# An audio tower on one core: the expert gates spread over partitions by DMA instead of by TensorE

## The chip, the cores and the metric

One core of a Trainium2 chip runs the whole kernel. The metric is device time in microseconds (us) of that core, the median of several executions. PE is TensorE, DVE is VectorE, ACT is ScalarE, POOL is GpSimd, SP is the sync engine that issues the DMAs.

## The reference

Input x is (64, 375, 16). It is cut into 45 patches for each of 64 sequences, embedded into 64 features, and then goes through two blocks, each of an attention and an expert layer with residuals. Only the last layer matters for the change. For each token, with x of 64 features:

```python
h = relu(einsum('baf,efh->ebah', x, eW1) + eb1)      # 4 experts, 64 -> 128
h = relu(einsum('ebah,ehg->ebag', h, eW2) + eb2)     # 128 -> 64
o = einsum('ebag,ego->ebao', h, eW3) + eb3           # 64 -> 64
shared = relu(relu(x @ sW1 + sb1) @ sW2 + sb2) @ sW3 + sb3
gates = softmax(x @ gW + gb); topv, topi = top_k(gates, 2); topw = softmax(topv)
out = shared + sum over the two chosen experts of topw * o
```

So each token has four gates, of which two are not zero. A gate may be applied ahead of the third layer, as gate * relu(second layer), if the bias eb3 is gated apart.

## The kernel before

The 64 sequences are two halves of 32. Half 0 lies on partitions 0 to 63 (features on partitions) and half 1 on 64 to 127. The tokens are cut into CHUNKS = 4 chunks of 8 sequences a half, CW = 360 columns. Chunks 0 and 1 are gate group 0, chunks 2 and 3 are group 1. Every step is a small function of a chunk, and for each engine the order in which the steps run is written out by hand as a long list of calls (PE from line 715, ACT from 1070, POOL from 1301, DVE from 1713). The eight PSUM banks are given out by a table, `psum_plan`: each bank lists the tiles that it holds one after another. `claim` waits until the tile before has been emptied; `arrived` waits until a tile is full; `evacuated` waits until it has been emptied. Every engine works strictly in the order of its list, so a wait holds all that is behind it.

The last expert layer, for chunk c, with i from 0 to 3 (half i // 2, pair of experts i % 2):

- DVE computes the gates of a group on token partitions, in a chain of 24 small steps from `gate_bias` to `weights`. One of them waits for ACT's `gate_exponent` and one for `gap_tanh` or `gap_exp`. `gates_hi` (L1679) and `gates_lo` (L1684) write each gate as a sum of two fp32r parts into `gp`, twice (for rows 0 to 63 and rows 64 to 127).
- PE's `gate_rows` (L634) multiplies `gp` with an identity, three matmuls a chunk, so that gates lie on rows. `gates_out` copies the tile into `gT` (ACT L1053 or DVE L1689). `gate_spread` (L669) multiplies a selector `gsel` with `gT`, one fp32r matmul for each (c, i), and so copies one gate over 64 partitions and another over the other 64, in PSUM.
- PE's `expert_first` (L647, L650) is six matmuls of fp32r for an expert and a chunk, `expert_out` brings both halves to SBUF with bias and relu (DVE L1697 or ACT L1061). `expert_second` (L661) fills tile ("e2", c, i); ACT's `second_out` (L1068) takes it to SBUF with bias `eb2` and relu.
- DVE's `gated` (L1705) multiplies the spread gates in PSUM with that, giving `ge`. `expert_third` (L687) multiplies with eW3 into ("fin", c), after `shared_third` (L677, L680) has put the gated eb3 and the shared layer there. `finish` (L1710) adds the residual and SP stores the chunk (L297).

Elsewhere in the kernel: `keep_busy` (L695) is 4 matmuls on a tile of zeros, whose result nobody reads, between the last `weigh` and `bn_average` of the first attention. `router_bias` (L461) puts the router's bias into PSUM, one matmul a chunk. A matmul of fp32 stands in the trace as two, one of fp32r as one.

Of the kernel before, what the change touches and what calls it, by code (L numbers as in the profile page):

```python
# [50 lines left out]
    ("eW3", 2 * D), ("eB3", P), ("gsel", HALVES * 2 * P),  # L51
# [14 lines left out]
def psum_plan():  # L66

    held = [  # L70
# [28 lines left out]
        1), ("hid", 0, 7), ("hid", 2, 4), ("hid", 2, 5), ("k1", 0), ("q2", 0), ("hid", 3, 2), ("st", 0), ("ret", 1),  # L99
        ("cen3", 3), ("e1", 0, 2, 1), ("k1", 3), ("e1", 1, 1, 1), ("e2", 0, 2), ("e2", 1, 3), ("e1", 2, 1, 0), ("e1", 2,  # L100
        2, 0), ("g", 0, 3), ("g", 3, 2)],
    ]
    plan = {}
    for b, tiles in enumerate(held):
        released = 0
        for use, tile in enumerate(tiles):
            plan[tile] = (b, use, released, tiles[use - 1] if use else None)
            released += not tile[0].endswith("+")
    return plan


def audio_tower_kernel(nc, xblk, wpack, out):
    plan = psum_plan()
    each = range(CHUNKS)
    with ExitStack() as ctx:
# [53 lines left out]
        b3s = sb("b3s", P, dt=F32R)  # L169
        router_bs = sb("router_bs", HALVES * NE, dt=F32R)  # L170
# [3 lines left out]
        e2 = sb("e2", 2, 4, CW)  # L174
# [9 lines left out]
        gp = sb("gp", CHUNKS, NT, P, dt=F32R)  # L184

        hl, x3, xk = q, x2, e2[:, 0]
# [100 lines left out]
        def _(sp):  # L287
# [7 lines left out]
            for c in each:  # L295
                evacuated(sp, ("fin", c))
                sp.dma_start(out[:, c], res[:, c, :]).then_inc(out_stored, 16)  # L297
# [1761 lines left out]
```

## Time and profile before

| | us |
|---|---|
| median of 3 runs | 138.04 (137.99 to 139.95) |
| the profiled execution, its own time | 137.98 |
| its span, first to last instruction | 136.2 |

The time of an execution holds 1.8 us that lie around the span. In the profile a busy share of PE is of the time that its matmuls take with pipelined ends, which are modelled. The chain of waits is followed back from the last instruction; each of its pieces gives the start and how long that piece stood on the chain. The granted clock of TensorE was 1.00 throughout, that is, 2.4 GHz.

### The profile page before, as it was taken

How to read it: one execution, taken by the hardware profiler on the slowest of the kernel's cores; microseconds unless marked ns; L12 is line 12 of the kernel's file. 1: busy time of each engine (PE TensorE's matmuls, PEld its weight loads, DVE VectorE, ACT ScalarE, POOL GpSimd, SP SyncE). 2: the span in 40 equal slices, each digit the busy share in tenths (PEclk: the TensorE clock that was granted, in tenths of full speed). 3: DMA queues.
4: the chain of work that ended last, by engine and by line, in shares of the span. 5: the costliest groups of instructions: out<-in, count | busy, mean ns of one | idle time of the engine just before them, and what ended most of it. 6: DMA issues, size and time to landing. Idle time of an engine off the chain costs nothing.

```text
span 136.2 us, 3833 instructions
## 1 busy us (share of the span) xinstructions
PE 131.4 (96%) x1514; PEld 80.8 (59%) x1514; DVE 91.1 (67%) x237; ACT 84.8 (62%) x174; POOL 29.8 (22%) x45
## 2 busy tenths in 40 slices
PE   6999999999999999999999999999999999999991
PEld 6644666898555875554665533657654676446550
DVE  0105777999449985545685526899993999857662
ACT  3048886546579534528999058999997788136010
POOL 5000066999915202260000002200000400000000
PEclk9999999999999999999999999999999999999999
DMA  4999000000000000000000000000000000000113
GB/s 124 316 427 442 34 0 5 0 5 5 2 2 0 5 0 5 0 0 0 0 5 0 5 0 7 0 5 0 5 2 5 0 0 5 0 0 2 54 54 108
DMA packets 1601, 5.55 MB, mean 41 GB/s; under 512 B 176, under 2 KB 816, under 8 KB 1456
## 3 DMA queue, kind: packets, MB, share of 16 engines
q1 hardware_dynamic: 1584, 5.31, 10.5%
q8 instruction: 12, 0.20, 0.6%
q14 instruction: 5, 0.04, 0.1%
HBM read 4.57 MB, written 0.74 MB: 39 GB/s over the span
## 4 chain that ended last, share of the span: by engine, by line
PE 88%; DMA 4%; ACT 3%; DVE 1%; SPq 1%; issue 1%
PE psum L515 8%; PE psum L368 8%; PE psum L661 8%; PE psum L647 5%; PE psum L495 5%; PE psum L687 4%; DMA X<-xblk 4%; PE psum L527 3%; PE psum L327 3%; PE psum L402 3%; PE psum L505 3%; PE psum L669 2%; PE psum L680 2%; PE psum L454 2%; PE psum L345 2%; PE psum L624 2%
## 5 line engine op out<-in xcount | busy, mean ns | idle before, releaser
L1068 ACT ACTIVATE e<-psum,W 128x360 f32<-128x360 f32 x16 | 8.5, 558 | 9.1 <-PE psum L661 9.1
L661 PE MATMUL psum<-hid,W 128*64 128x360 f32 x64 | 13.6, 477 | 0.0
L1294 POOL TENSOR_TENSOR xl<-x,xh 128x360 fp32r<-128x360 f32 x4 | 3.5, 886 | 45.4 <-DVE xh L1492 45.1
L368 PE MATMUL psum<-sq,W 128*128 128x360 f32 x32 | 12.7, 487 | 0.2 <-ACT sq L937 0.2
L1515 DVE TENSOR_SCALAR hid<-psum 128x360 f32<-128x360 f32 x17 | 8.6, 528 | 5.9 <-PE psum L505 5.9
L515 PE MATMUL psum<-hid,W 128*64 128x360 f32 x64 | 12.3, 485 | 0.0
L943 ACT ACTIVATE rstd<-psum,eps 128x360 f32<-128x360 f32 x20 | 11.2, 558 | 1.8 <-PE psum L368 1.3
L937 ACT ACTIVATE sq<-psum 128x360 f32<-128x360 f32 x16 | 7.5, 467 | 7.1 <-PE psum L345 4.9
L1705 DVE TENSOR_TENSOR ge<-psum,e 128x360 f32<-128x360 f32 x16 | 7.8, 527 | 6.0 <-PE psum L669 3.6
L1697 DVE TENSOR_SCALAR hid<-psum,W 128x360 f32<-128x360 f32 x21 | 11.6, 583 | 0.4 <-PE psum L650 0.4
L1385 DVE TENSOR_TENSOR x<-psum,rstd 128x360 f32<-128x360 f32 x16 | 8.4, 530 | 4.1 <-ACT rstd L947 3.9
L947 ACT ACTIVATE rstd<-rstd 128x360 f32<-128x360 f32 x20 | 10.0, 503 | 0.4
L1011 ACT ACTIVATE hid<-psum 128x360 f32<-128x360 f32 x15 | 6.6, 472 | 5.7 <-PE psum L505 5.7
L647 PE MATMUL psum<-xh,e1s 64*128 64x360 f32 x64 | 8.8, 352 | 0.0
L495 PE MATMUL psum<-xh,w1s 64*128 64x360 f32 x64 | 8.4, 340 | 0.0
L1281 POOL TENSOR_SCALAR e<-x 128x360 f32<-128x360 f32 x4 | 4.5, 1113 | 16.9 <-DVE x L1385 16.8
L368 PEld LDWEIGHTS psum<-sq,W 128*128 128x128 f32 x32 | 5.4, 188 | 4.3 <-issue 1.9
L687 PE MATMUL psum<-ge,W 128*64 128x360 f32 x32 | 7.8, 472 | 0.0
L1375 DVE SCALAR_TENSOR_TENSOR z<-psum,tokW_centred,rstd 128x360 f32<-128x360 f32 x4 | 2.4, 592 | 7.7 <-ACT rstd L947 7.6
L661 PEld LDWEIGHTS psum<-hid,W 128*64 128x64 f32 x64 | 4.6, 136 | 4.1 <-issue 2.9
L647 PEld LDWEIGHTS psum<-xh,e1s 64*128 64x128 f32 x64 | 5.4, 185 | 2.4 <-issue 2.1
L1288 POOL TENSOR_TENSOR xl<-x,xh 128x360 fp32r<-128x360 f32 x4 | 3.5, 886 | 15.0 <-ACT xh L998 15.0
(212 smaller groups left out, 304.1 us busy)
## 6 DMA issues: line engine op xcount, KB each, us to landing
W<-wpack SPq DMA_DIRECT2D x1, 2410.0 KB, 11.8
X<-xblk SPq DMA_DIRECT2D x4, 368.0 KB, 5.3
out<-X SPq DMA_DIRECT2D x4, 180.0 KB, 1.9
W<-wpack SPq DMA_DIRECT2D x1, 387.0 KB, 6.5
W<-wpack SPq DMA_DIRECT2D x1, 193.5 KB, 2.4
```

The costliest lines, as they stand in the source:

```text
L368: mm(ps(t), w("mean"), sq[:, c, :], start=True, stop=True).then_inc(full(t), 1)
L495: mm(ps(pair[h]), w1s[half[h], i, m, :], xh[half[h], c, :], start=(i == 0), stop=False)
L515: last = mm(ps(t, half[h]), w("W2", m * D, D), hid[:, c % 2, h * MT + m, :], start=False, stop=(m == MT - 1))
L647: mm(ps(pair[h]), e1s[half[h], i, x * P:(x + 1) * P], x4h[half[h], c, :], start=(i == 0), stop=False)
L661: last = mm(ps(t, half[j]), w("eW2", x * D, D), hid[:, c % 2, h * EX + x, :], start=True, stop=True)
L687: last = mm(ps(t, half[1 - h]), w("eW3", pair * D, D), ge[:, c % 2, i, :], start=False, stop=(pair == 1))
L943: f(rstd[:, c, :], ps(t), ACT.Ln, bias=eps[:, 0:1]).then_inc(free(t), 1)
L947: f(rstd[:, c, :], rstd[:, c, :], ACT.Exp, scale=-0.5).then_inc(rstd_ready[i], 1)
L1068: f(e2[:, c % 2, i, :], ps(t), ACT.Relu, bias=w("eb2", i % 2, 1)).then_inc(free(t), 1)
L1385: tt(by_batch(dst[:, c, 0:CW]) if i > 1 else xa[:, c, :, 0:TOK], by_batch(ps(t)), by_batch(rstd[:, c, :]), ALU.mult).then_inc(free(t), 1)
L1515: ts(hid[:, c % 2, i, :], ps(t), 0.0, None, ALU.max).then_inc(free(t), 1)
L1697: ts(hid[:, c % 2, h * EX + x, :], ps(t), w("eb1", x, 1), 0.0, ALU.add, ALU.max).then_inc(free(t), 1)
```

## The change

1. `gate_spread` and ACT's `second_out` are called no more. The gates are spread by SP, with two DMAs for each (c, i), 32 in all. Each reads eight rows of SBUF (eight copies of one gate, on partitions 64 + 2i + j, and every eighth after it) and writes each of them to eight of 64 partitions of `gsp`. To have the eight copies there, `gates_hi` and `gates_lo` write eight copies each, the low part of these into a second tensor `gp2`, and `gate_rows` adds the two in PSUM. `gate_rows_out` (ACT, all four) copies the upper 64 rows to SBUF in fp32 for the DMAs; `gates_out` (now DVE, all four) waits for it.
2. `gated` reads the second layer straight from PSUM: max(psum, -eb2) * gate. That is (relu(psum + eb2) - eb2) * gate, and the missing eb2 * gate goes into the third bias: `third_bias` (PE, 8 matmuls of 16 columns by 64) computes eW3^T eb2 once, `third_bias_out` (DVE) adds it to eb3, and POOL splits the sum (`split_third_bias`).
3. `keep_busy` is gone. `centre_early(0)` and `router_bias(1)` stand ahead of `bn_average`, `third_bias` and `router_bias(0)` behind it among the `centre_early`. The PSUM table and the order of all five lists are new, with steps moved between DVE and ACT.

```diff
 @block.sync
+            def spread_gates(c, i):
+                sp.wait_ge(rows_ready[c], 1)
+                if c >= 2:
+                    evacuated(sp, ("e2", c - 2, i))
+                for j in range(2):
+                    copies = q[D + 2 * i + j:P:8, c, 0:CW].rearrange("p (o n) -> p o n", o=1)
+                    sp.dma_start(gsp[half[j], c % 2, i, :], copies.broadcast_to([8, D // 8, CW]))\
+                        .then_inc(spread[c][i], 16)
+            spread_gates(0, 0)
...
+            spread_gates(3, 3)
+            store(0)
...
 def gate_rows(c):
-                pe.wait_ge(gp_ready[c // 2], 1)
+                pe.wait_ge(gp_ready[c // 2], 2 if c < SENT else 1)
...
+                    last = mm(at, gp[:, c, u, :], columns, start=True, stop=(c >= SENT))
+                    if c < SENT:
+                        last = mm(at, gp2[:, c, u, :], columns, start=False, stop=True)
+            def third_bias():
...
+                for h in range(HALVES):
+                    for pair in range(2):
+                        for r in (0, D // 2):
+                            last = mm(b[r:r + 2 * HALVES * EX, D * (1 - h):D * (2 - h)],
+                                      w("eb2s", (pair * 2 + h) * 2 * HALVES * EX, 2 * HALVES * EX),
+                                      w("eW3", pair * D, D), start=(pair == 0), stop=(pair == 1))
-            keep_busy(("cen2", 1), 4)
+            centre_early(0)
+            router_bias(1)
             bn_average()
-            centre_early(0)
             centre_early(1)
+            third_bias()
             centre_early(2)
+            router_bias(0)
             centre_early(3)
 def gates_hi(g):
+                if 2 * g < SENT:
+                    copies, _ = gate_parts(g, 8)
+                    nc.vector.tensor_copy(parts[:, :, 8:16, :], copies).then_inc(gate_step[g], 1)
+                nc.vector.tensor_copy(parts[:, :, 0:8:4, :], gates).then_inc(gate_step[g], 1)
 def gates_lo(g):
+                if 2 * g < SENT:
...
+                    tt(sums[:, tiles, 8:16, :], copies, parts[:, :, 8:16, :], ALU.subtract).then_inc(gp_ready[g], 1)
+            def gate_rows_out(c):
+                t = ("gt", c)
+                arrived(act, t)
+                f(q[half[1], c, 0:CW], ps(t, half[1]), ACT.Copy).then_inc(rows_ready[c], 1)
 def gated(c, i):
-                t = ("g", c, i)
+                t = ("e2", c, i)
                 arrived(dve, t)
-                evacuated(dve, ("e2", c, i))
+                dve.wait_ge(spread[c][i], 32)
...
-                tt(ge[:, c % 2, i, :], ps(t), e2[:, c % 2, i, :], ALU.mult).then_inc(free(t), 1)
+                stt(out=ge[:, c % 2, i, :], in0=ps(t), scalar=least2[:, i % 2:i % 2 + 1], in1=gsp[:, c % 2, i, :],
+                    op0=ALU.max, op1=ALU.mult).then_inc(free(t), 1)
```

SENT is 4, so all chunks go by DMA. The new order of PE around the two groups' gates, and of DVE in the same stretch:

```python
# PE: gate_rows(0), centre(4, h3, 2), shared_second(1), variance_and_centre(4, 2, h3, 3), expert_second(0, 2),
#     variance(4, 3), gate_rows(1), shared_third(0), gate_logits(2), expert_second(0, 1), gate_logits(3),
#     expert_second(0, 3), shared_first(1), expert_third(0, 0), expert_second(1, 2), expert_third(0, 2),
#     expert_first(2, 0), shared_second(2), expert_first(2, 1), expert_first(2, 2), shared_third(1),
#     expert_third(0, 1), expert_second(1, 1), expert_third(0, 3), expert_second(2, 0), gate_rows(2), gate_rows(3),
#     then 12 expert_third, 8 expert_second, 5 expert_first, 1 shared_second, 2 shared_third
# DVE: gates_lo(0), add_h3(2), expert_out(0, 3, 1), add_h3(3), gates_out(0), s2_out(1, 0), gated(0, 0),
#     normalise(4, x4, 2), gates_out(1), normalise(4, x4, 3), gated(0, 2), then group 1's chain with
#     gated(0, 1), gated(0, 3), gated(1, 0), gated(1, 2) among it
```

## Rows read from the trace of the kernel before

**Rows 1.** The page: span, busy time and share of each engine.
```profile
span 136.2 us, 3833 instructions
PE 131.4 (96%) x1514; PEld 80.8 (59%) x1514; DVE 91.1 (67%) x237; ACT 84.8 (62%) x174; POOL 29.8 (22%) x45
```

**Rows 2.** The page: busy tenths in 40 slices of 3.4 us.
```profile
PE   6999999999999999999999999999999999999991
DVE  0105777999449985545685526899993999857662
```

**Rows 3.** Chain in order of time: start us, us on the chain, what. Gate matmuls.
```profile
105.00 0.36 PE psum L669
...
105.97 0.68 PE psum L669 x4
...
122.25 0.53 PE psum L669 x2
...
123.28 0.28 PE psum L634 x3
...
125.52 1.52 PE psum L669 x8
```

**Rows 4.** Chain in order of time, around the first attention's batch norm.
```profile
33.00 1.09 PE psum L695 x8
...
38.00 0.28 PE psum L461
...
44.10 0.64 PE psum L461 x3
```

**Rows 5.** Groups by line and form: busy us, mean ns | idle before.
```profile
L1068 ACT ACTIVATE e<-psum,W 128x360 f32<-128x360 f32 x16 | 8.5, 558 | 9.1 <-PE psum L661 9.1
...
L1705 DVE TENSOR_TENSOR ge<-psum,e 128x360 f32<-128x360 f32 x16 | 7.8, 527 | 6.0 <-PE psum L669 3.6 <-issue 1.2 <-PE psum L687 1.0
...
L1499 DVE TENSOR_TENSOR onehot<-first,lmx 128x384 bf16<-128x384 f32 x4 | 2.2, 554 | 0.1
...
L1492 DVE CAST xh<-x 128x360 fp32r<-128x360 f32 x3 | 1.0, 349 | 0.1
```

**Rows 6.** Timeline of VectorE: start us, us, what, idle before it and its releaser.
```profile
94.04 1.09 DVE L1532 SCALAR_TENSOR_TENSOR x<-x,W 128x360 f32<-128x360 f32 x2
...
105.40 0.53 DVE L1705 TENSOR_TENSOR ge<-psum,e 128x360 f32<-128x360 f32 x1 [1.69 <-PE psum L669]
...
114.19 0.21 DVE L1581 TENSOR_TENSOR ga<-ga,gs 128x48 f32<-128x48 f32 x1
114.44 0.20 DVE L1585 TENSOR_REDUCE gs<-ga 128x12 f32<-128x48 f32 x1
...
127.93 2.29 DVE L1705 TENSOR_TENSOR ge<-psum,e 128x360 f32<-128x360 f32 x5 [1.04 <-PE psum L687]
```

**Rows 7.** Chain in order of time: the steps of the last layer on TensorE.
```profile
109.42 0.53 PE psum L647 x4
...
115.03 0.76 PE psum L661 x4
...
127.80 0.36 PE psum L677
...
130.03 0.30 PE psum L687
...
131.23 2.11 PE psum L687 x13
```

**Rows 8.** The sync engine's timeline: DMA issues of the input.
```profile
1.17 1.85 SPq L291 DMA_DIRECT2D X<-xblk  x4
```

**Rows 9.** Instructions on the output tensor: duration ns min/median/max, first and last start.
```profile
L297 SPq DMA_DIRECT2D out<-X x4: 332/338/347, 125.6 to 134.0; - x4
```

**Rows 10.** The page: issues of DMA, KB each, median us from issue to landing.
```profile
out<-X SPq DMA_DIRECT2D x4, 180.0 KB, 1.9
```

**Rows 11.** Windows, the last 11 us: busy us (count) by engine, clock, DMA share, GB/s.
```profile
125.00:136.20 11.20, 8.33 (x44) 4.07 (x40) 6.05 (x12) 1.12 (x2) 0.00 (x0) 1.00 0.18 67
```

More of the change, by code:

```diff
@@ L838, in _ @@
             expert_first(0, 0)
[L839 to L840 removed]
+            expert_first(1, 0)
             encode_first(2)
@@ L852, in _ @@
-            expert_second(1, 0)
-            expert_second(0, 2)
-            scores_pair(1)
-            expert_first(1, 3)
-            shared_second(1)
-            retrieve_pair(1)
-            expert_second(1, 2)
-            expert_second(0, 1)
-            centre(4, h3, 2)
-            gate_rows(0)
-            gate_rows(1)
-            variance_and_centre(4, 2, h3, 3)
-            expert_second(1, 1)
-            gate_spread(0, 0)
-            variance(4, 3)
-            gate_spread(1, 0)
@@ L868, in _ @@
-            gate_spread(1, 2)
-            gate_spread(0, 2)
-            gate_spread(0, 1)
-            expert_second(1, 3)
-            gate_logits(2)
-            expert_second(0, 3)
-            gate_logits(3)
-            shared_first(1)
-            expert_first(2, 0)
-            expert_first(2, 1)
+            expert_first(1, 3)
+            retrieve_pair(1)
+            gate_rows(0)
+            centre(4, h3, 2)
+            shared_second(1)
+            variance_and_centre(4, 2, h3, 3)
@@ new lines, in _ @@
+            expert_second(0, 2)
+            variance(4, 3)
+            gate_rows(1)
+            shared_third(0)
+            gate_logits(2)
+            expert_second(0, 1)
+            gate_logits(3)
+            expert_second(0, 3)
+            shared_first(1)
+            expert_third(0, 0)
+            expert_second(1, 2)
+            expert_third(0, 2)
+            expert_first(2, 0)
+            shared_second(2)
+            expert_first(2, 1)
+            expert_first(2, 2)
+            shared_third(1)
@@ L878, in _ @@
+            expert_third(0, 1)
+            expert_second(1, 1)
+            expert_third(0, 3)
+            expert_second(2, 0)
+            gate_rows(2)
+            gate_rows(3)
+            expert_third(1, 0)
+            expert_third(1, 2)
+            expert_second(1, 3)
+            expert_first(2, 3)
             expert_first(3, 0)
-            shared_second(2)
-            expert_first(2, 2)
-            shared_second(3)
             expert_first(3, 1)
@@ L1337, in _ @@
             split_lo(3)
-            remainder(b3s[:, :], "eB3", half[1])
+            cast(gsel_all, "gsel")
+            split_third_bias()
+            split_third_bias_low()
             cast(e1s[:, 0], "eW1")
@@ L1697, in expert_out, with third_bias_out, spread_out, gated @@
                 ts(hid[:, c % 2, h * EX + x, :], ps(t), w("eb1", x, 1), 0.0, ALU.add, ALU.max).then_inc(free(t), 1)
-            def gated(c, i):
+            def third_bias_out():
+                arrived(dve, "b3p")
+                b = bank[plan["b3p"][0]]
+                ts(least2[:, :], w("eb2"), -1.0, None, ALU.mult)
+                for r in (0, D // 2):
+                    rows = slice(r, r + 2 * HALVES * EX)
+                    last = tt(b3f[rows, :], b[rows, 0:P], w("eB3", rows=rows), ALU.add)
+                last.then_inc(free("b3p"), 1)
+                evacuated(dve, "b3p")
+            def spread_out(c, i):
                 t = ("g", c, i)
                 arrived(dve, t)
-                evacuated(dve, ("e2", c, i))
+                if c >= 2:
+                    evacuated(dve, ("e2", c - 2, i))
+                nc.vector.tensor_copy(gsp[:, c % 2, i, :], ps(t)).then_inc(free(t), 1)
+            def gated(c, i):
+                t = ("e2", c, i)
+                arrived(dve, t)
+                dve.wait_ge(spread[c][i], 32)
                 if c >= 2:
                     arrived(dve, ("fin", c - 2))
-                tt(ge[:, c % 2, i, :], ps(t), e2[:, c % 2, i, :], ALU.mult).then_inc(free(t), 1)
+                stt(out=ge[:, c % 2, i, :], in0=ps(t), scalar=least2[:, i % 2:i % 2 + 1], in1=gsp[:, c % 2, i, :],
+                    op0=ALU.max, op1=ALU.mult).then_inc(free(t), 1)
             def finish(c):
@@ L1886, in _ @@
             gates_lo(0)
+            add_h3(2)
+            expert_out(0, 3, 1)
+            add_h3(3)
+            gates_out(0)
             s2_out(1, 0)
-            gates_out(0)
             gated(0, 0)
             normalise(4, x4, 2)
-            split4_hi(2)
+            gates_out(1)
             normalise(4, x4, 3)
-            gated(1, 0)
-            gated(1, 2)
             gated(0, 2)
@@ L1914, in _ @@
             top_ranks(1)
-            expert_out(2, 3, 1)
-            expert_out(3, 3, 0)
+            gated(1, 2)
             top_rank(1)
@@ L1937, in _ @@
             gated(1, 1)
-            gated(0, 3)
+            expert_space(2)
+            expert_out(2, 2, 1)
+            finish(0)
+            gates_out(2)
             gates_out(3)
             gated(1, 3)
-            finish(0)
+            expert_out(2, 3, 1)
+            expert_space(3)
+            expert_out(3, 0, 1)
+            expert_out(3, 1, 0)
+            expert_out(3, 2, 0)
             gated(2, 0)
+            expert_out(3, 3, 0)
+            s2_out(3, 0)
+            expert_out(3, 2, 1)
+            s2_out(3, 1)
             gated(2, 2)
+            expert_out(3, 3, 1)
             gated(3, 0)
+            gated(3, 2)
             gated(2, 1)
-            gated(3, 2)
-            gated(3, 1)
             gated(2, 3)
             finish(1)
+            gated(3, 1)
             gated(3, 3)
@@ L2040, in pack_weights @@
         put("eb2", a["L1_ffn_eb2"][x][:, None], D * (x % 2), x // 2)
+        for h in range(HALVES):
+            for r in range(2):
+                put("eb2s", a["L1_ffn_eb2"][x][:, None], D * (x % 2), (((x // 2) * 2 + h) * 2 + r) * HALVES * EX + h * EX + x)
     return pack
```

544 lines of the change are left out of this document (276 added, 268 removed), and 52 rows, old and new, of the table held.

## The prediction

> **What bounds the kernel now.** I read the page's busy times first: PE is busy for 96% of a span of 136.2 us, the others for two thirds or less [rows 1]. Then the slices: PE stands at 9 in every slice but the first and the last, while VectorE is at 9 only in stretches, among them those of 88 to 102 and of 105 to 116 us, where the gates are computed [rows 2]. Then the chain of waits in order of time: from the first X tile to the last matmul it lies on PE with few breaks, the matmuls that spread the gates included [rows 3]. ScalarE waits 9.1 us for PE before its `second_out` [rows 5], so ScalarE isn't late in the last layer. The reader should see a full PE: work taken from PE's list comes off the time one for one, as long as its successors are ready; work taken from ScalarE comes off nothing. The profiled execution took 137.98 us, 1.8 more than its span, and lies 0.06 below the median of 138.04; the sum is made against 137.98.
>
> **The change part by part.**
>
> *Spread matmuls removed from PE.* There are 16. On the chain they stand as 0.36 for one, 0.68 for four, 0.53 for two and 1.52 for eight [rows 3]; that is 3.09 us for 15, and one more at the 0.19 of a matmul in the group of eight: 3.28 us. All lie between other PE work, so all of it is taken: -3.3. `second_out` takes 8.5 us from ScalarE (16 by about 0.56, less their overlap) and counts nothing.
>
> *gate_rows doubled.* Three matmuls of 120 columns stood 0.28 on the chain [rows 3]; twelve more in four chunks: 4 x 0.28 = +1.1.
>
> *keep_busy out, other work into its place.* The four matmuls hold 1.09 us [rows 4] in which PE would wait for the batch statistics. `centre_early(0)` and a `router_bias` replace them, about 0.9 us, and `third_bias` goes into the wait that follows. What counts is what leaves the full part behind: two of four `router_bias`, 0.28 and a third of 0.64 [rows 4]: -0.5. `third_bias` is 16 short passes. I take nothing for it; were the wait shorter than I think, it costs at most what 16 passes of 45 to 64 columns can, and by the pieces for small matmuls of `gate_rows` (0.09 each) that is 1.4 us. VectorE's `third_bias_out` stands before `clip_y(3)`, whose user on PE comes some 2 us later; nothing. The clock was 1.00 (2.4 GHz) all through; PE idles some 0.2 us more at this place than before, so I give the clock nothing.
>
> *gated from PSUM.* It becomes a scalar_tensor_tensor. The old one repeats every 0.44 us (five in 2.29, less one duration of 0.53, by four); the form with a scalar operand repeats every 0.50 (two in 1.09, one being 0.59) [rows 6]. 16 x 0.06 = 1 us on VectorE. It no longer waits for ScalarE's copy.
>
> *VectorE's side of the gate chain.* This is where PE can run dry: group 1's `gate_rows(2)` waits for `gates_lo(1)`. I set the two lists against each other from `gate_logits(3)` on. PE has 13 steps before `gate_rows(2)` in the new list besides `shared_first`: four `expert_second` at 0.60 to 0.76 [rows 7], say 0.60 where they run among their like; four `expert_third` at 0.33 (13 passes in 2.11 us, two each) [rows 7]; three `expert_first` at 0.54 (the eight from 109.42 to 115.03, less two shared_second of 0.6) [rows 7]; one `shared_second` 0.6; one `shared_third` 1.12 (two between 127.80 and 130.03) [rows 7]; `shared_first` 0.77. Sum 2.4 + 1.3 + 1.6 + 0.6 + 1.1 + 0.8 = 7.8 us. VectorE has 24 small steps. A small step whose successor waits for it costs 0.25 (114.19 to 114.44 [rows 6]), and about half of that where independent work follows; with 14 of the one and 10 of the other 4.6 us. Four `gated` at 0.50 are 2.0. The writes of the parts: 0.25 each for the two old ones, and two new ones of 384 elements, between 0.35 (a copy of 360) and 0.55 (384 elements in two inputs) [rows 5]: 1.4. Sum 8.0 us. So VectorE is 0.2 us behind PE: +0.2, with 0 and +0.8 as the ends (all but six of the 24 small steps at 0.25 give the latter). For group 0 the two new writes, 0.9 us, are met by three expert evictions fewer in VectorE's list there, 1.5 us; nothing.
>
> *After gates_lo(1).* PE has 1.1 (gate_rows) + 12 x 0.33 + 8 x 0.65 + 5 x 0.54 + 0.6 + 2.2 = 15.8 us; VectorE has 10 gated, 8 expert and 2 shared evictions and 4 finishes at 0.50 and 2 gates_out at 0.44, together 12.9 us. PE is still the longer, so the end is PE's; the tail behind the last matmul (finish, store) stays.
>
> *The DMAs.* Nothing in the trace goes from SBUF to SBUF. The nearest are the stores: 128 rows of 1440 bytes, 0.34 us to issue [rows 9], 1.9 us from issue to landing [rows 10]. The X loads issue every 0.46 us (1.85 by four) [rows 8]. A spread moves 64 rows of 1440 bytes, 92 KB, and 32 of them 2.9 MB. In the last 11.2 us the DMA engines were busy for 0.18 of 16 x 11.2, 32 engine-us, at 67 GB/s, 750 KB [rows 11]: 23 GB/s for one engine. 92 KB are then 4.0 engine-us, 0.25 us if 16 engines share them. The issue, 0.34 to 0.46, is the slower. So a pair lands 0.8 + 1.9 = 2.7 us after its rows are in SBUF, and a further pair every 0.8. The need, with R0 as the time at which chunk 0's rows lie in SBUF (0.6 us after `gate_rows(0)`): PE has about 5.2 us between `gate_rows(0)` and `gate_logits(2)`, which needs `normalise(4, 2)`, which stands behind `gated(0, 0)` in VectorE's list. gated(0, 0) can start at R0 + 2.8 and normalise ends at R0 + 3.8; it is wanted by R0 + 4.6. Cover 0.8 us. `gated(1, 0)`, fifth pair, lands at R0 + 5.9 and is wanted at R0 + 7.9; cover 2 us. The last pair of chunk 3 lands some 8 us after chunk 2's rows, and is wanted near the end of 15.8 us. So the DMAs are hidden: 0. If a cover fails, every further us of delay costs one. Below zero the DMAs can't be.
>
> There is a rule that speaks against this change. The Trainium skill (DMA: Bandwidth & Descriptors, "Why a DMA increments its semaphore by 16 and not by 1") states that the number of DMA engines is the largest up to 16 that divides the slowest dimension of both access patterns; the source here has 8 as its slowest dimension, so only 8 of 16 would work. Each spread would then take 0.51 us by the 23 GB/s above instead of 0.25, a pair 1.0 us, and the fifth pair would land about 0.9 us later than I reckon. By that rule the cover of 2 us still holds and the sum stays; no run here shows the engines of such a copy, and it makes the slower rival below likelier.
>
> *Sum.* -3.3 + 1.1 - 0.5 + 0.2 = -2.5: 137.98 - 2.5 = 135.5 us.
>
> **The rivals.**
>
> *A. Spreads land late, slower than before.* `gated(0, 0)` holds VectorE, and behind it normalise, the logits, and PE. For it: the copies are of a kind that the trace doesn't show, reading 8 partitions for 64, through one queue in order. Against it: the covers above. It decides from 0.8 us of delay in the first pair or 2 us in the fifth. If copies cost twice the stores (pairs every 2 us, landing 3.8 us), the first comes 1.9 + 1.2 us late less 0.8, 2.3 us lost; the sixth pair comes at R0 + 14 and is wanted at R0 + 9 + 2.3, 2.7 more. 135.5 + 5.0 = 140.5 us.
>
> *B. The gain is lost to VectorE.* The gate chain is late not by 0.2 but by 0.8, group 0 by 0.5 as well (gated(0, 0) waits within it), and the last `gated` fall behind: with PE's spread matmuls gone, a gated op now sits directly between two PE steps that share few fillers. VectorE already idled 1.69 us for one such tile [rows 6]. Together +1.8: 137.0 us. For it: VectorE's nines in both stretches [rows 2]; against: evictions moved to ScalarE, which has room.
>
> *C. More is gained than removed.* ScalarE and the PSUM banks of 16 tiles come free, and where fp32r matmuls stood between fp32 ones the next group costs 0.76 instead of 0.60 [rows 7]; six such places go: -1.0, and -0.7 if the small stall by the chain vanishes and one place of the first half gains as well. 135.5 - 1.7 = 133.8 us.
>
> *D. The change does not do what it says*: the time comes from the new orders alone. The orders of the first 80 us are rewritten, with the same work; up to 1 us either way, inside the others' ranges.
>
> **How the numbers follow.** The forecast (134.6 to 136.3) gets 0.45, B 0.22, C 0.20, A 0.13. A measurement of this kernel tells about 2% from no change: faster means below 135.3, slower above 140.8. Faster: C whole, and 0.20 of the forecast's 0.45, since 135.5 lies next to the bound: 0.40. Slower: A's cases beyond 140.8, somewhat under half of it, and a remainder for a mishap of the kind that a new order brings: 0.10. Same: 0.50. The range goes from 133.5 (C's lower side) to 138.4 (B with one more us, and the mild cases of A, in which one cover fails): about 0.15 is left out, most of it above.
>
> **What would show it.** In the changed profile: L669 and L1068 are gone; `gate_rows` shows 24 matmuls; PE's busy time is 2 to 3 us lower with its share still 95% or more; the spreads issue every 0.34 to 0.46 us and land after about 2 us; VectorE's wait for a spread DMA is short before `gated(0, 0)` and none after; the gap on PE before `gate_rows(2)` is below 0.5 us. I am wrong if `gated` waits for DMAs by more than 1 us in total on a path that PE waits for, if PE shows gaps of over 1 us at gate_logits(2) or gate_rows(2), or if the first attention differs by more than 1 us from before.

## The result: slower by two per cent

The changed kernel takes 141.04 us (median of 4 runs, 140.22 to 141.5) where the kernel before, run beside it, takes 138.16. The ratio is 1.0204, 95% interval 1.0168 to 1.024. The profiled execution took 140.22 us with a span of 138.4, against 137.98 and 136.2 before. The forecast was 135.5, the range 133.5 to 138.4: the sign is wrong and the range was missed. Against a line at 2% the interval leaves it open on which side the loss lies; that there is a loss is clear. (Medians here are of all executions of a kernel, ratios only of those in the faster of the two states that executions fall into, so the two can differ a little.)

The page of the changed kernel; the first lines answer to [rows 1] and [rows 2], the last ones are its chain's shares, its gating group (before: the L1705 line of [rows 5]) and its new transfers:

```profile
span 138.4 us, 3858 instructions
PE 131.6 (95%) x1518; PEld 78.1 (56%) x1518; DVE 94.2 (68%) x240; ACT 81.8 (59%) x166; POOL 32.3 (23%) x48
...
PE   6999999998999999999999999999989998999991
...
DMA  4999000000000000000000000000003443034453
...
PE 77%; DVE 7%; DMA 6%; SPq 5%; issue 2%; ACT 1%; DVEq 0%
...
L1789 DVE SCALAR_TENSOR_TENSOR ge<-psum,least,gsp 128x360 f32<-128x360 f32 x16 | 9.2, 587 | 5.4 <-DMA gsp<-q 3.6
...
gsp<-q SPq DMA_DIRECT2D x32, 90.0 KB
```

Sixteen matmuls of 370 ns are gone, and yet PE is as busy as before. VectorE waited 3.6 us for spreads. The DMA engines, idle in this stretch before, run at 3 to 5 tenths. And the chain of waits, which lay on PE for 88% of the span before, lies on it for 77% now, and leaves it, among others, for the sync engine's issues (SPq) and for one transfer.

To see where the time went, the program is cut at three points that both kernels have. The window of each last layer, from the first `gate_logits` to the start of the last `finish`, is a row with busy time (and count) of PE, PE's weight loads, VectorE, ScalarE, GpSimd, then the granted clock, DMA share and GB/s. Before:

```profile
83.73:133.37 49.64, 49.27 (x564) 29.12 (x560) 39.70 (x115) 33.27 (x68) 3.49 (x4) 1.00 0.03 10
```

After:

```profile
85.39:134.97 49.58, 48.00 (x559) 27.13 (x556) 40.24 (x115) 28.91 (x59) 3.63 (x4) 1.00 0.25 68
```

- Up to the first `gate_logits`: 83.73 before, 85.39 after, **+1.66 us**. None of the gating is done there; of the change's parts only the third bias, the filler and the new orders fall into it.
- The last layer on PE: 49.64 and 49.58, **-0.06**. Its busy time fell by 1.27 us, but its idle time rose from 0.37 to 1.58, by 1.21.
- Behind the last matmul: 133.37 to 133.96 before (one `finish`), 134.97 to 136.17 after (two in a row), **+0.61**.

The sum is +2.21, the difference of the spans. (The profiled execution of the changed kernel was its fastest; the medians differ by 2.9.)

The PE timeline after shows the doubled `gate_rows(0)` (L671 the high part, L673 the low) and the two idle stretches that are new:

```profile
102.17 0.29 PE L671 MATMUL psum<-ident_r,gp 128*128 128x120 f32 x1 [0.61 <-issue]
102.30 0.28 PE L673 MATMUL psum<-ident_r,gp 128*128 128x120 f32 x1
102.41 0.27 PE L671 MATMUL psum<-ident_r,gp 128*128 128x120 f32 x1
...
102.74 0.28 PE L673 MATMUL psum<-ident_r,gp 128*128 128x120 f32 x1
102.95 0.82 PE L380 MATMUL psum<-X,W 64*64 64x360 f32 x4
...
115.29 0.60 PE L698 MATMUL psum<-xh,e1s 64*128 64x360 f32 x4 [0.46 <-DVE ge L1789]
```

Starts are 0.11 us apart, where I had reckoned 0.09. Six take 0.78 us here, six 0.85 from 106.56 to 107.41, twelve 1.46 from 119.10 to 120.56: 3.1 for the 24, where of the 12 before six took 0.81 together and two threes 0.27 and 0.28: 1.36.

VectorE's timeline shows who waits for the spreads, and the two `finish` (L1795) at the end:

```profile
107.38 0.59 DVE L1789 SCALAR_TENSOR_TENSOR ge<-psum,least,gsp 128x360 f32<-128x360 f32 x1 [2.18 <-DMA gsp<-q]
...
111.71 0.59 DVE L1789 SCALAR_TENSOR_TENSOR ge<-psum,least,gsp 128x360 f32<-128x360 f32 x1 [0.43 <-DMA gsp<-q]
...
113.23 0.59 DVE L1789 SCALAR_TENSOR_TENSOR ge<-psum,least,gsp 128x360 f32<-128x360 f32 x1 [0.32 <-DMA gsp<-q]
...
131.01 1.59 DVE L1789 SCALAR_TENSOR_TENSOR ge<-psum,least,gsp 128x360 f32<-128x360 f32 x3 [0.68 <-DMA gsp<-q]
...
134.97 1.20 DVE L1795 SCALAR_TENSOR_TENSOR X<-psum,W,X 128x360 f32<-128x360 f32 x2 [0.64 <-PE psum L738]
```

And the chain of waits names the queue (start, time on the chain, what):

```profile
103.55 0.73 SPq L306
104.33 0.60 SPq L306
104.97 0.59 SPq L306
...
109.12 0.59 SPq L306
109.76 3.38 DMA gsp<-q
113.23 0.59 DVE ge L1789
```

Chunk 0's rows lay in SBUF at 103.55. The first gated op began at 107.38, so the first pair took 3.8 us, not 2.7. The fifth pair's second transfer was issued at 109.76 and landed 3.38 us later, 9.6 us after the rows, not 5.9; it was wanted, by my own reckoning, at 7.9. Issues stand 0.7 us apart (8 steps from 103.55 to 109.12), a pair 1.4 us, not 0.8.

### The profile page after: what moved, and what is told of

It is laid out like the page before. It is cut to its first block, busy times and chain, and to the rows that moved or that the text cites. A ratio compares the mean times of both kernels' runs of the same rounds, so it can differ in the third digit from the quotient of the medians.

```text
span 138.4 us, 3858 instructions
## 1 busy us (share of the span) xinstructions
PE 131.6 (95%) x1518; PEld 78.1 (56%) x1518; DVE 94.2 (68%) x240; ACT 81.8 (59%) x166; POOL 32.3 (23%) x48
## 4 chain that ended last, share of the span: by engine, by line
PE 77%; DVE 7%; DMA 6%; SPq 5%; issue 2%; ACT 1%; DVEq 0%
PE psum L550 8%; PE psum L403 8%; PE psum L712 5%; PE psum L530 5%; PE psum L698 5%; SPq L306 4%; DMA X<-xblk 4%; PE psum L738 3%; PE psum L362 3%; PE psum L562 3%; PE psum L540 2%; DMA gsp<-q 2%; PE psum L485 2%; PE psum L578 2%; DVE e L1478 2%
## 5 line engine op out<-in xcount | busy, mean ns | idle before, releaser
L1789 DVE SCALAR_TENSOR_TENSOR ge<-psum,least,gsp 128x360 f32<-128x360 f32 x16 | 9.2, 587 | 5.4 <-DMA gsp<-q 3.6
L1046 ACT ACTIVATE hid<-psum 128x360 f32<-128x360 f32 x17 | 7.3, 468 | 9.1 <-PE psum L540 9.1
L1764 DVE TENSOR_SCALAR hid<-psum,W 128x360 f32<-128x360 f32 x17 | 9.7, 579 | 0.1
L1566 DVE TENSOR_SCALAR hid<-psum 128x360 f32<-128x360 f32 x15 | 7.4, 524 | 3.4 <-PE psum L540 3.4
L1104 ACT ACTIVATE hid<-psum,W 128x360 f32<-128x360 f32 x15 | 7.9, 558 | 2.8 <-PE psum L701 2.7
L738 PE MATMUL psum<-ge,W 128*64 128x360 f32 x32 | 8.4, 472 | 0.0
L530 PEld LDWEIGHTS psum<-xh,w1s 64*128 64x128 f32 x64 | 5.3, 184 | 2.9 <-issue 2.2
```

The lines of the kernel that those rows point to most:

```text
L530: mm(ps(pair[h]), w1s[half[h], i, m, :], xh[half[h], c, :], start=(i == 0), stop=False)
L738: last = mm(ps(t, half[1 - h]), w("eW3", pair * D, D), ge[:, c % 2, i, :], start=False, stop=(pair == 1))
L1104: f(hid[:, c % 2, h * EX + x, :], ps(t), ACT.Relu, bias=w("eb1", x, 1)).then_inc(free(t), 1)
L1764: ts(hid[:, c % 2, h * EX + x, :], ps(t), w("eb1", x, 1), 0.0, ALU.add, ALU.max).then_inc(free(t), 1)
L1789: stt(out=ge[:, c % 2, i, :], in0=ps(t), scalar=least2[:, i % 2:i % 2 + 1], in1=gsp[:, c % 2, i, :], op0=ALU.max, op1=ALU.mult).then_inc(f ...
```

## The experiments

All ratios are to the kernel before, run beside each; a difference of 0.01 is 1.4 us.

**The new order through the first attention.** `att_old` is the changed kernel with the order and PSUM plan of before, on all engines, through `weigh(3)` and the values' evictions; `att_new` is the kernel before with the new ones there. The edits are lists of calls moved; the heart of it on PE, in `att_old`:

```
-            scores(1)
             query(2)
-            values(0)
-            query(3)
+            scores(1)
             scores(2)
+            query(3)
+            values(0)
             scores(3)
-            turn(0)
             values(1)
+            turn(0)
```

> The changed kernel with the old order of all four compute engines up to the last weigh of the first attention, and the rest as changed. Theory 1 (two losses of their own: 1.5 us by the new order of the first attention, some 2.5 us in the last layer where the spreads are late): 141.0 - 1.5 = 139.5 us, and the batch norm's average comes at about 34.1 us of the span instead of 35.6. Theory 2 (the whole loss is the spreads', later waits swallow an earlier start): 140.7 to 141.3 us. Theory 3 (the gate chain's own work on VectorE and PE is the loss, not the DMAs): as theory 1 here.

Measured: 139.92 us, 1.0157 [1.0093, 1.0221]. The batch norm's matmul starts at 33.81 (35.55 in the changed kernel), `centre_late(0)` at 37.19 (38.92), the first `gate_logits` at 84.67 (85.39): 1.7 us are won in the attention, and 1.0 of them lost again before the last layer. I take it that the order there was made for other arrivals; `old85` below, which puts back the order of that stretch too, bears this out.

> The kernel before with the new order up to the last weigh, and the rest as before. Theory 1: 138.1 + 1.5 = 139.6 us. Theory 2: within 0.4 us of 138.1, since the part behind the first attention takes up a late start nowhere in theory 1 but everywhere in theory 2.

Measured: 139.3 us, 1.0101 [1.0049, 1.0153]: with nothing of the gating changed, the order alone costs 1.4 us. Its batch norm's matmul starts at 36.04 against 34.05. This is the "rival D" of the prediction; its sign was open, and I had put it inside the other ranges.

What is seen inside: `probabilities` (e times 1/sum, both in SBUF) and its neighbours on VectorE. The instructions of that line before, then after:

```profile
L1427 DVE TENSOR_TENSOR e<-e,rinv x4: 524/678/941, 25.4 to 29.6; 128x360 f32<-128x360 f32 x4
```

```profile
L1478 DVE TENSOR_TENSOR e<-e,rinv x4: 554/868/1218, 24.9 to 30.8; 128x360 f32<-128x360 f32 x4
...
  PE psum L449: 0.5, 1
```

The same instruction takes 0.52 to 1.22 us by its company, and PE's `turn` (L449) waits 0.5 us for it. VectorE's last statistics end at 33.73 before, at 35.17 after.

**POOL's order alone.** `att_pool` gives the changed kernel POOL's old order only: five calls are moved up, `keys_out(0)` and `(1)` and `add_h01(0)` to `(2)`:

```
+            keys_out(0)
             cast(router_bs[half[0], :], "routerb", half[0])
-            keys_out(0)
+            keys_out(1)
             remainder(router_bs, "routerb", slice(NE, D))
-            keys_out(1)
...
+            add_h01(0)
             cast(ident_b[:, :], "ident")
             cast(w1_hi, "W1")
-            add_h01(0)
+            add_h01(1)
...
```

> The changed kernel with only GpSimd's order through the first attention as before (the three compute engines keep the new one). In the changed trace VectorE's multiplications of two SBUF tiles (L1478) take 0.55 to 1.22 us beside GpSimd's work, before 0.52 to 0.94. If GpSimd's place in the attention is what costs the 1.1 us: 140.1 us. If it is the order on PE and VectorE (scores of chunk 2 behind values and a query, VectorE idle for them): 140.8 to 141.2.

Measured: 141.2 us, 1.021 [1.0157, 1.0263], no better than the changed kernel. The four multiplications grew instead of shrinking (866/1206/1590 ns). So POOL's list isn't the cause by itself. That the cause is how the lists of PE, VectorE and POOL meet is my reading of this; which pair of neighbours costs most wasn't taken apart further.

**No spreads.** `no_spread` leaves out the 32 transfers, and the gating multiplies by a tile that has long been there:

```
-            spread_gates(0, 0)
...
-                dve.wait_ge(spread[c][i], 32)
-                stt(out=ge[:, c % 2, i, :], in0=ps(t), scalar=least2[:, i % 2:i % 2 + 1], in1=gsp[:, c % 2, i, :],
+                stt(out=ge[:, c % 2, i, :], in0=ps(t), scalar=least2[:, i % 2:i % 2 + 1], in1=rstd[:, c, :],
```

> The changed kernel without the 32 spread DMAs; the gating reads another tile (the deviations) in place of the spread gates, so the output is not the reference's. Nothing waits for a spread. It bounds what all DMA waits cost. Theory 1: 141.0 - 2.2 = 138.8 us, with no idle time of VectorE ahead of the gating. Theory 3: 140.5 us or more, since gate_rows, the parts and the chain stay.

Measured: 139.86 us, 1.0137 [1.0089, 1.0184], 0.9 us below the changed kernel by the ratios, 1.2 by the medians. Its last-layer window:

```profile
86.01:134.46 48.45, 47.31 (x559) 27.17 (x556) 39.96 (x116) 28.79 (x59) 3.64 (x4) 1.00 0.03 9
```

1.13 us shorter than in the changed kernel. But PE still idles 1.14 us, and its gap before `gate_rows(0)` is the same 0.61: that one isn't the transfers'. Nor do the matmuls last longer with the transfers: in both windows the largest groups have the same mean (`expert_second` 474 ns, the first part of `expert_first` 358 and 359, `expert_third` 472).

**Both.** `old_nospread` joins `att_old` and `no_spread`.

> Both first cuts at once: the old order through the first attention, and no spread DMAs (the gating reads the deviations in place of the gates, so the output is not the reference's). Each alone took 1.1 and 1.2 us off 141.0. If the two losses are independent: 138.7 us, still not below the 138.1 of the kernel before, and then 2 us or more are lost in places that neither of the two explains. If they overlap: 139.5 us.

Measured: 138.94 us, 1.0059 [1.0028, 1.0089]. The two losses add, and it still isn't faster than before.

**What makes the spreads late.** `plain` puts in place of each 8-fold read a plain copy of the 64 rows (every partition its own row, so the gates are not spread as they should be):

```
-                    copies = q[D + 2 * i + j:P:8, c, 0:CW].rearrange("p (o n) -> p o n", o=1)
-                    sp.dma_start(gsp[half[j], c % 2, i, :], copies.broadcast_to([8, D // 8, CW]))\
+                    sp.dma_start(gsp[half[j], c % 2, i, :], q[D:P, c, 0:CW])\
```

> The changed kernel with each spread replaced by a plain copy of the 64 rows 64 to 127 (same bytes, same number of DMAs, no row read eight times, 64 as slowest dimension on both sides, so the gating gets other rows and the output is not the reference's). In the one_dma run 16 engines at 0.88 busy moved no more bytes per us (113 to 125 GB/s) than 8 engines here (131). If it is where the copies are read from (few ports of SBUF, or few engines) that limits the rate: an issue takes 0.35 us instead of 0.59, GB/s in the spreads' windows doubles, time 139.9 to 140.3 like no_spread. If any copy between two places of SBUF is so slow: issue 0.59, 141.0.

Measured: 139.8 us, 1.0128 [1.0088, 1.0169], as if there were no transfers. Its spread line (ns min/median/max) and its landing:

```profile
L305 SPq DMA_DIRECT2D gsp<-q x32: 461/596/842, 104.0 to 129.3; - x32
...
DMA to landing us min/median/max: 2.0/2.1/3.6
```

The issue is as slow as in the changed kernel (0.60 against 0.59 us), the landing 2.1 us like the stores' 1.9 [rows 10]. VectorE waits 1.2 us for them, once, instead of 3.6. So the price is neither the issue nor the bytes. But `plain` changes two things at once, each row is read once and the rows have 64 places to come from, so it doesn't tell whether the repeated reading costs or the few engines do. One window, 106 to 112, shows how many engines were at work; the changed kernel, then `plain`:

```profile
106.00:112.00 6.00, 5.99 (x59) 3.08 (x59) 3.82 (x10) 3.56 (x8) 0.82 (x1) 1.00 0.48 131
```

```profile
106.00:112.00 6.00, 5.86 (x59) 2.93 (x57) 3.92 (x10) 3.58 (x9) 0.82 (x1) 1.00 0.60 141
```

A share of 0.48 of 16 engines is 7.7 engines' worth, as if eight were nearly always busy, at 17 GB/s each (131 by 7.7), and the other eight idle. The Trainium skill (DMA: Bandwidth & Descriptors, "Why a DMA increments its semaphore by 16 and not by 1") has the number of engines divide the slowest dimension of both sides, here 8 and 64; by that rule no more than eight could work, and the trace agrees. `plain` uses 9.6 engines' worth of time, which eight can't give, at 14.7 GB/s each.

**The copies four partitions apart.** `eight` moves the eight copies of a gate to other partitions. To do that VectorE writes them in four operations of 192 elements instead of two of 384, so its work ahead of `gate_rows` changes too:

```
-                    copies = q[D + 2 * i + j:P:8, c, 0:CW].rearrange("p (o n) -> p o n", o=1)
+                    at = D + (i // 2) * 32 + 2 * (i % 2) + j
+                    copies = q[at:at + 29:4, c, 0:CW].rearrange("p (o n) -> p o n", o=1)
```

> The changed kernel with the eight copies of a gate four partitions apart (64 + 32h + 4k + x) instead of eight apart (64 + g + 8k). VectorE writes the copies in four operations of 192 elements instead of two of 384. If the ports that the source rows lie on are the limit, eight of them instead of four are read: the packets get shorter, GB/s while spreads run rises from 131 towards 200, VectorE's waits for spreads of 0.3 to 0.7 us go, and the time falls to about 140.2. If the eight engines or the issue at 0.59 us are the limit: 141.0 to 141.4.

Measured: 140.78 us, 1.0188 [1.0152, 1.0223]; some 0.2 us better, within the intervals. Its window, one of its issues, and the same window of `new_best` (below), which has the same copies:

```profile
106.00:112.00 6.00, 5.85 (x59) 2.91 (x57) 3.53 (x9) 3.60 (x8) 0.82 (x1) 1.00 0.32 115
```

```profile
109.37 1.80 SPq L307 DMA_DIRECT2D gsp<-q  x1
```

```profile
106.00:112.00 6.00, 5.58 (x58) 2.61 (x56) 4.72 (x14) 3.61 (x8) 0.82 (x1) 1.00 0.40 146
```

Each busy engine moves 22.5 GB/s (115 by 5.1) and 22.8 (146 by 6.4), the stores' rate, instead of 17. The packets are quicker, and eight engines fed by issues 0.65 us apart no longer fill. The low total of 115 isn't the copies': one issue of `eight` stood 1.80 us at 109.37 and the transfer before it took 4.04 us to land, for a reason that the trace doesn't show; `gated(0, 3)` waited 1.17 us for that one. No issue of `new_best` took over 0.76, and it moved 146 GB/s, more than the changed kernel's 131. So the timing of `eight` says little about the copies; the kernels with both repairs, below, say more.

**One wide DMA.** `one_dma` spreads with 16 transfers of 128 rows, its copies on neighbouring partitions, so that 16 engines share each:

```
+                copies = q[D + 16 * i:D + 16 * i + 16, c, 0:CW].rearrange("p (o n) -> p o n", o=1)
+                sp.dma_start(gsp[:, c % 2, i, :], copies.broadcast_to([16, 8, CW])).then_inc(spread[c][i], 16)
```

> The changed kernel with one DMA for each (c, i) instead of two: the copies of a gate stand on eight neighbouring partitions, so 16 rows, each read eight times, go to 128 partitions. 16 issues instead of 32 and 16 as slowest dimension instead of 8. Theory 1: an issue still takes 0.6 to 0.8 us, so a tile's spread is ready 0.6 us earlier for the first and some 3 us earlier for the fifth; VectorE's 0.4, 0.3 and 0.7 us waits for spreads go, its first wait falls from 2.2 to about 1.5: 141.0 - 1.5 = 139.5 us. If the bytes and not the issues are the limit: 140.5 to 141. Theory 3: 141.0.

Measured: 142.44 us, 1.0334 [1.028, 1.0388], the slowest of all.

```profile
L305 SPq DMA_DIRECT2D gsp<-q x16: 544/1260/1924, 104.5 to 130.8; - x16
...
DMA to landing us min/median/max: 3.8/5.0/6.2
```

```profile
106.00:112.00 6.00, 5.86 (x51) 2.67 (x49) 2.94 (x6) 4.02 (x8) 0.58 (x1) 0.95 0.88 113
```

All 16 engines are at work (0.88), and together they move less: 8 GB/s each (9.6 in the window from 125 to 131, with 0.87 and 133 GB/s). More engines gave no more bandwidth here. Besides, the strided write of the low part takes VectorE 0.84 us instead of 0.55, PE stands idle for 1.16 of the 3 us from 100 on, and the granted clock is then 0.52 of 2.4 GHz, about its lower level of 1.2, from 103 to 106:

```profile
100.00:103.00 3.00, 1.84 (x72) 1.49 (x71) 2.83 (x10) 2.27 (x4) 0.00 (x0) 1.00 0.00 0
103.00:106.00 3.00, 3.00 (x12) 1.63 (x13) 1.62 (x4) 0.94 (x2) 0.00 (x0) 0.52 0.04 7
```

In the changed kernel an idle 0.61 us at the same place was followed by a clock of 1.00. The clock isn't what makes `one_dma` slow: of its four executions two had a mean clock of 1.00 and took 142.36 and 142.33 us, two had 0.986 (the profiled one) and 0.988 and took 143.14 and 142.52.

**No low part.** `no_low` leaves out the gates' low part (fp32r remainder): 12 `gate_rows` matmuls and two VectorE writes fewer; the gates are then rounded once to fp32r.

```
-                    if c < SENT:
-                        last = mm(at, gp2[:, c, u, :], columns, start=False, stop=True)
```

> The changed kernel without the low part of the eight copies: gate_rows is 12 matmuls instead of 24, and VectorE has two operations of 384 elements fewer. The gates in the gating keep only the rounded part. In the changed kernel's trace six matmuls of gate_rows take 0.7 to 0.8 us, where I had reckoned 0.56. If PE's and VectorE's added work is on the path: -1.3 (12 matmuls at 0.11) to -1.8 us, 139.2 to 139.7. If only the DMAs hold the last layer: 140.5 to 141.

Measured: 139.9 us, 1.0118 [1.0075, 1.0161], 1.2 us better. `gate_rows(0)` starts at 101.56 instead of 102.17: the gap before it was VectorE's writing of the low part.

```profile
100.32 1.15 PE L473 MATMUL psum<-pT,v 45*64 45x45 f32 x64 [0.21 <-issue]
101.56 0.52 PE L671 MATMUL psum<-ident_r,gp 128*128 128x120 f32 x3
```

**The old order up to the last layer.** `old85` keeps the order and PSUM plan of before for the first 85 us (only `third_bias` is added, behind the `centre_early`), then the new last layer; `old85_nospread` is the same without transfers.

> The changed kernel with the order (and the PSUM table) of the kernel before up to the start of the gate logits, some 85 us, on all engines; third_bias stands behind the four centre_early. Only the last layer is new. att_old starts the middle stretch (first centre_late to first gate logits) at the old time and takes 47.5 us for it, the kernel before 46.6. If that is the new order's: 139.9 - 0.9 = 139.0 us. If the stretch is longer for the two cleared tensors or the third bias, which stay here: 139.9.

Measured: 139.82 us, 1.0095 [1.0062, 1.0129], 0.6 of a per cent below `att_old`, with intervals that overlap. The middle stretch gives less back: without transfers, the last layer starts at 84.42 in `old85_nospread` and at 85.23 in `old_nospread`, after batch norms that start together (34.31 and 34.25). Against the changed kernel (1.0204) the old order of the first 85 us is worth 1.5 us, and as much between `no_spread` and `old85_nospread`.

> The same without the spread DMAs (the gating reads the deviations, so the output is not the reference's): what the last layer of the change would be with free spreads, next to the last layer before. PE has 3.3 us of spread matmuls less and, as measured, 1.6 us of gate_rows more. If PE's work is what counts: 138.1 - 1.7 = 136.4 us. By the sum of the single cuts: 139.0 - 1.2 = 137.8 us, and then 1.4 us go to places where PE waits or to its shorter runs.

Measured: 138.28 us, 1.0026 [0.9991, 1.0061]. This is the sharpest reading of the forecast: old order, free transfers, and the time is that of before.

```profile
84.42:132.89 48.47, 47.33 (x559) 27.19 (x556) 39.65 (x115) 28.79 (x59) 3.58 (x4) 1.00 0.03 9
```

PE is busy 1.94 us less than before and 1.17 us shorter in this window; the start is 0.69 us later, the tail 0.61 longer. Most of the 0.69 can be placed. With no filler PE idles 1.04 us before the batch norm's matmul, which starts at 34.31, 0.26 later than before; `third_bias` then takes 0.56 between the last `centre_early` and `centre_late(0)`, where PE had idled 0.17 before, and `centre_late(0)` starts at 37.71 instead of 37.12, 0.59 later.

**The repairs together.** `old85_best` is `old85` with the copies of `eight` and without the low part; it still spreads all gates. It was timed twice, as `best_again` with more executions. `best_nospread` leaves out its transfers; `new_best` has both repairs in the new order.

> Old order for 85 us, the eight copies four partitions apart, and no low part of the copies (the gating's gates are rounded once): all that helped so far, the spreads kept. 139.0 - 1.1 - 0.3 = 137.6 us, 0.5 below the kernel before.

> The same kernel as old85_best (the order of before through the first 85 us, copies four partitions apart, no low part, spreads kept), timed again in more rounds, since its ratio of 0.990 came with an interval of 0.018. If the repairs together really pay, the ratio comes out between 0.985 and 0.995 with an interval that stays below 1; if that value came from few runs, it comes out like old85_nospread, 1.00. Last layer (first gate_logits to the last finish's end) 48.6 us.

Measured: 138.28 us, 0.9896 [0.9807, 0.9984], and again 137.67 us, 0.9946 [0.9914, 0.9979]. The first ratio rests on two executions, 137.46 and 135.96 us, so the second is the one to use: faster than before by 0.7 us by the ratios, 0.4 by the medians, well inside 2%.

> old85_best without the 16 spreads; the gating multiplies by a tile that has long been there, so the output is not the reference's. What is left of the transfers' price once the copies lie four partitions apart: my theory is nearly nothing (0 to 0.4 us, 136.5 to 137.0), since with the low part gone the pairs have more time. Rival: the spreads still cost their 1.2 us, and this kernel gives 135.5 to 136.0, 1.5% or more below the kernel before.

Measured: 136.96 us, 0.9925 [0.9902, 0.9948]. By the ratios 0.3 us are left for the transfers, by the medians 0.7. Its window shows the lightest PE list of all, without the spreads and with 12 `gate_rows` as before; the second line is that of `old85_best`, with the transfers:

```profile
84.21:131.56 47.35, 46.25 (x547) 26.04 (x544) 38.87 (x114) 28.70 (x59) 3.50 (x4) 1.00 0.03 10
```

```profile
84.84:132.20 47.36, 46.29 (x547) 26.07 (x544) 38.94 (x114) 28.68 (x59) 3.48 (x4) 1.00 0.20 72
```

The last layer takes the same 47.4 us in these two profiles, though VectorE waits 2.0 us for transfers in the second: with both repairs they are nearly hidden.

> The changed kernel in its own new order, with copies four partitions apart and without the low part; otherwise nothing moved. Beside best_again it differs in the order of the first 85 us alone. If the new order's price is independent of the last layer (theory), it is 1.1 to 1.8 us above best_again, some 138.5 to 139.2; if part of the repairs' gain needs the old order (rival), it stays at 139.5 or more.

Measured: 138.62 us, 1.0035 [1.0001, 1.007]; 0.0089 above `best_again`, 1.2 us. The new order's price is about the same with the repairs as without (1.5).

## Why the prediction was wrong

The change's costs, measured one at a time: the new order of the first 85 us 1.2 to 1.5 us (`new_best` against `best_again`, the changed kernel against `old85`; that of the attention alone 0.7 and 1.4 in its two pairs), the spreads 0.9 to 1.2 (`no_spread`), the low part 1.2 (`no_low`). Together 3.3 to 3.9, and the kernel without all three, `best_nospread`, is 0.0279 of ratio or 3.9 us below the changed one.

By the prediction's own steps, in the profiled executions, where the forecast was -2.5 and the result +2.2, 4.7 apart:

*The first 85 us* (forecast -0.5, measured +1.66): 2.2 us of the miss and its largest part. The prediction credited `keep_busy`'s removal with 0.5 and called the new orders "up to 1 us either way, inside the others' ranges". Both fell. The filler was in a wait, so putting `centre_early` into it is worth something only if the wait stays where it was; the statistics came 1.44 us later, and the batch norm's matmul with them, at 35.55 instead of 34.05. And `third_bias`, taken at nothing because it would stand in a wait, didn't fit into it whole: from that matmul to `centre_late(0)` PE takes 3.37 us without idling, where it took 3.07 before, 0.17 of it idle. The wrong step is having read the new list only where its content changed. A list that is reordered on several engines is an edit of its own; starting from a well-packed order, as here, it can easily lose.

*The spread matmuls off PE and `gate_rows` doubled* (forecast -2.2). The first half was right: in `best_nospread`, with the spread matmuls out and 12 `gate_rows` matmuls as before, PE's busy time in the window is 3.0 us lower (49.27 to 46.25), near the 3.28 of the sum. The second step was mis-sized: the doubled `gate_rows` cost 1.7 (3.1 against 1.36), not 1.1, as I had made a quick unit (0.09 each) of a short row of the chain. 0.6 of the miss.

*PE's waits for VectorE* (forecast +0.2). Group 0, put at nothing ("met by three expert evictions fewer"), is where it failed: PE idles 0.61 us before `gate_rows(0)`, with the transfers or without, and not in `no_low`. The evictions saved stand elsewhere than between the logits and the rows, where the write of the low part, 0.55 us, lies in full. Group 1 held: `gate_rows(2)` comes at 119.10 without a gap. Net 0.4 of the miss; with the 0.6 of the term above that is 1.0, where the windows of `no_spread` and before (48.45 and 49.64, so -1.2 for a forecast of -2.0) give 0.8.

*The DMAs* (forecast 0, measured 0.9 to 1.2 in time). In the profiles they account for 1.13 us of the window: 0.44 as idle time and 0.69 as busy time. Since the matmuls have the same mean durations with and without transfers, the 0.69 is not longer work: they overlap less, which the modelled ends show as busy. The failed step is the price of a transfer: issue 0.59 us against 0.34 to 0.46, landing 3.4 against 1.9, delays of 1.1 us in the first pair and 3.7 in the fifth, both beyond the point from which rival A decides. By the covers of 0.8 and 2 us these delays should have cost 0.3 and 1.7, more than was measured, so the covers were, if anything, too small. Rival A's mechanism, transfers that hold VectorE and PE through it, is shown by `no_spread` and `plain`. Its price of 5.0 us was much too high: of the 3.6 us that VectorE waited, PE had other work for most. I had used the stores' rate for reads of another kind; the rule on eight engines, weighed and left out of the sum, gave a pair of 1.0 us (a spread of 0.50, where the prediction has 0.51), nearer to the 1.4 measured than my 0.8.

*The tail* (forecast 0, measured +0.61). The new PE list ends with chunks 2 and 3 alternating, so both get their last matmul together and two `finish` stand behind it, where one did. I wrote "the tail stays" without reading the last lines of the new list.

By the windows the terms are 2.2 (first 85 us), 0.8 (`gate_rows` and group 0), 1.1 (transfers) and 0.6 (tail): 4.7, the whole miss. Rival B (the gain lost to VectorE, 137.0) named the right engine for one part of it; the step of 0.50 us for a `gated` was right (three in 1.59). The clock was 1.00, as forecast. Of the three signs of being wrong that the prediction named, two came: `gated` waited 3.6 us for transfers, part of it on the chain, and the first attention ended 1.5 us later. The other, gaps of over 1 us on PE, did not; its longest new gap is 0.61.

What stays open: what the filler's removal and `third_bias` cost each by themselves (the trace of `old85_nospread` places 0.59 us at them, but neither was tried alone), which neighbours in the new attention order cost most, and how the slower spreads divide between rows read eight times and only eight engines.

## What to carry to other kernels

Where a kernel's diff rewrites its orders, walk the new list against the old through every stage, the end included, and give that a term of its own; here it outweighed what the change was about. Work taken from the bounding engine is worth only what its producers' chain allows: for the first gate group the write added between logits and rows stood as a gap of 0.61 us on PE, for the second it was hidden, and 1.2 us of PE's freed time turned into waits. A DMA that replicates rows isn't priced by a store of the same size: look at how many engines can share it, and where the rows lie that it reads again and again.

## What the runs showed of the hardware

- A copy of 64 rows of 1440 bytes within SBUF took 0.59 to 0.61 us to issue, whether it reads each row once or eight times, against 0.34 for a store of 128 rows [rows 9]. These are medians; single issues took from 0.46 to 0.85, and in `eight` one took 1.80.
- Landing took 2.1 us (median) when each row is read once, and 5.0 (median, 180 KB each) when sixteen neighbouring rows are read eight times each by sixteen engines; with eight rows read eight times each on eight engines it took 3.4 in the one case that the changed kernel's chain shows, when transfers had queued up. Each busy engine moved 17 GB/s with copies eight partitions apart, 22.5 four apart, 8 with neighbours. In a window of 6 us the totals were 131, 146 and 113 GB/s, the second of them (`new_best`) held by its issues. With each row read once (`plain`) it was 14.7 GB/s for each busy engine, 141 in all. The Trainium skill (SBUF — State Buffer, "Door 1: The DMA port swizzle (why `[64,N]` ≈ `[32,N]`)") lets four neighbouring partitions share one DMA port with the four that lie 32 further on; by that rule the eight copies stand on four ports when they are eight apart, on eight when four apart, and the sixteen neighbours on four. The rates of one engine agree with it in their order (22.5 with a port to each, 17 with two to a port, 8 with four); no run here shows the ports themselves.
- A product of two SBUF tiles of 128x360 on VectorE took from 0.52 to 1.59 us while GpSimd worked beside it, with no wait that the profile names. The Trainium skill (SBUF — State Buffer, "🔬 SBUF: two separate sides") tells of one pair of ports for which an operation with two SBUF inputs and a GpSimd operation that reads SBUF take turns; the trace agrees, as the operations beside them with one SBUF input or none (`e<-psum,mx`, `rsum<-e`) kept their 0.52.
- fp32r matmuls of 128x120 in a row start every 0.11 us.
